# One row of DRAM for each chunk's block products and factors, and one repeated transfer to load it

### What is the reference?

```python
xn = _layernorm(x)
q, k, v = silu(dwconv(xn @ W.T))          # 16 heads of 128; k * 128 ** -0.5
a    = sigmoid(xn @ Wa.T + ba)            # decay of each row of the state
beta = sigmoid(xn @ Wb.T + bb)            # one factor per head and token
def step(St, inp):
    kt, qt, vt, at, bt = inp
    Sk = einsum('bhij,bhj->bhi', St, kt)
    err = Sk - vt
    Sn = at[..., None] * St - (bt[..., None] * err)[..., None] * kt[:, :, None, :]
    ot = einsum('bhij,bhj->bhi', Sn, qt)
    return Sn, ot
...
x = x + s * silu(ffn(xn))                 # s: the normed, gated, projected outputs
```

### What does the change do?

The own products of a chunk and its 32 factors lie in one DRAM row for each batch and head; the row decays lie with the head first. Each of the two is loaded by one transfer whose source is repeated over the partitions, in place of 4 + 4 and 8 transfers. The tiles `gs` and `bet` become one tile `own`. The factors are stored by the first part straight into the new rows, in runs of 32 values.

```diff
+OWNW = NBL * BL * BL + C
 ...
-        "nbeta": (BATCH * H, SEQ), ..., "gown": (NCH, BATCH, H, NBL, BL * BL),
-        "phi": (NB, BATCH, H, D), ...
+        ..., "own": (NCH, BATCH, H, OWNW),
+        "phi": (H, NB, BATCH, D), ...
 ...
             for b in range(BATCH):
-                sp.dma_start(scratch["nbeta"][b * H:(b + 1) * H], beta[:, b * SEQ:(b + 1) * SEQ]).then_inc(stored, 16)
+                sp.dma_start(scratch["own"][:, b, :, NBL * BL * BL:].rearrange("c h t -> h c t"), beta[:, b * SEQ:(b + 1) * SEQ].rearrange("h (c t) -> h c t", t=C)).then_inc(stored, 16)
 ...
-                gown = scratch["gown"].rearrange("(c q) b h k (u n) -> q c b h k u n", q=4, u=BL)
+                gown = scratch["own"][:, :, :, 0:NBL * BL * BL].rearrange("(c q) b h (k u n) -> q c b h k u n", q=4, k=NBL, u=BL)
 ...
-                sp.dma_start(scratch["phi"].rearrange("(f p) b h i -> p f b h i", p=P)[:, :, b, bass.ds(h, 1)].rearrange("p f h i -> p f (h i)"), rows[:, 0:2]).then_inc(r_stored, 16)
+                sp.dma_start(scratch["phi"][bass.ds(h, 1), :, b].rearrange("h (f p) i -> p (h f) i", p=P), rows[:, 0:2]).then_inc(r_stored, 16)
 ...
-    SMALL = 16
+    SMALL = 2
+    OWN = NBL * BL * BL
 ...
-        gs = sb("gs", [P, 2, NBL, BL * BL])
-        bet = sb("bet", [P, 2, C])
+        own = sb("own", [P, 2, OWNW])
 ...
             def load_small(c, slot):
-                for iq in range(QD):
-                    part = slice(iq * BH, (iq + 1) * BH)
-                    sp.dma_start(gs[part, slot].rearrange("p k n -> p (k n)"), scratch["gown"][bass.ds(c, 1)].rearrange("c b h k n -> (c b h) (k n)")).then_inc(small_in[slot], 16)
-                    sp.dma_start(bet[part, slot], scratch["nbeta"][:, bass.ds(c * C, C)]).then_inc(small_in[slot], 16)
-                for u in range(BL):
-                    sp.dma_start(phir[u * H:(u + 1) * H, slot].rearrange("p k b i -> p (k b) i"), scratch["phi"][bass.ds(c * NBL, NBL)].rearrange("n b h i -> h (n b) i")).then_inc(small_in[slot], 16)
+                src = scratch["own"][bass.ds(c, 1)].rearrange("c b h n -> (c b h) n")
+                sp.dma_start(own[:, slot], src.unsqueeze(0).to_broadcast([QD, BH, OWNW])).then_inc(small_in[slot], 16)
+                src = scratch["phi"][:, bass.ds(c * NBL, NBL)].rearrange("h n b i -> h (n b i)")
+                sp.dma_start(phir[:, slot].rearrange("p k b i -> p (k b i)"), src.unsqueeze(0).to_broadcast([BL, H, NBL * BATCH * D])).then_inc(small_in[slot], 16)
 ...
-                g = gs[:, slot, blk].rearrange("p (t u) -> p t u", t=BL)
+                g = own[:, slot, blk * BL * BL:(blk + 1) * BL * BL].rearrange("p (t u) -> p t u", t=BL)
 ...
-                    return link.put(STT(E[:, t], N[:, t], bet[:, slot, blk * BL + t:blk * BL + t + 1], rL[:, t], ALU.mult, ALU.mult))
+                    return link.put(STT(E[:, t], N[:, t], own[:, slot, OWN + blk * BL + t:OWN + blk * BL + t + 1], rL[:, t], ALU.mult, ALU.mult))
```

More of the change, by code:

```diff
@@ L37, in build @@
     more = {
-        "nbeta": (BATCH * H, SEQ), "kqw": (1 + NWIN, P, BATCH, H, 2 * C), "tab": (NCH, P, BATCH, H, TABW),
-        "gram": (NWIN + 3, BATCH, H, BL, UNITS * 2 * BL), "gown": (NCH, BATCH, H, NBL, BL * BL),
-        "phi": (NB, BATCH, H, D), "dec": (BATCH, 1 + NWIN, H, D),
+        "kqw": (1 + NWIN, P, BATCH, H, 2 * C), "tab": (NCH, P, BATCH, H, TABW),
+        "gram": (NWIN + 3, BATCH, H, BL, UNITS * 2 * BL), "own": (NCH, BATCH, H, OWNW),
+        "phi": (H, NB, BATCH, D), "dec": (BATCH, 1 + NWIN, H, D),
     }
```

### What does the profiler show before the change?

The page is one execution under the profiler, slowest core; times in us unless marked ns, Lnnn a source line. Parts: engine busy times, 40 slices in busy tenths (PEclk is TensorE's granted clock), DMA queues, the critical chain, the costliest instruction groups (busy, mean ns, idle before and its releaser), DMA issues. The chain is left out here.

```text
span 6309.4 us, 106173 instructions
## 1 busy us (share of the span) xinstructions
PE 4918.1 (78%) x31348; PEld 3640.7 (58%) x31348; DVE 3937.7 (62%) x10759; ACT 2070.8 (33%) x3423; POOL 2103.2 (33%) x3081
## 2 busy tenths in 40 slices
PE   2777787777477777777777777777776999999998
PEld 1343343334266666666666666666674666666665
DVE  3688888888477766776776777677672333333333
ACT  2576776667111111111111111111112322333331
POOL 0100000000266666666666766766660000000000
PEclk9888898889688888888888888888888999999999
DMA  0477676777544444444444444444433100111100
GB/s 27 139 143 157 143 156 144 151 150 148 142 126 142 126 135 131 138 128 128 143 125 135 131 137 128 129 142 126 135 122 124 34 19 29 40 41 40 41 21 10
DMA packets 982909, 694.72 MB, mean 110 GB/s; under 512 B 763536, under 2 KB 885536, under 8 KB 973856
## 3 DMA queue, kind: packets, MB, share of 16 engines
q1 hardware_dynamic: 982592, 691.28, 41.2%
HBM read 440.93 MB, written 250.13 MB: 110 GB/s over the span
## 5 line engine op out<-in xcount | busy, mean ns | idle before, releaser
L425 PE MATMUL pj<-xnT,w 128*128 128x512 f32 x2048 | 896.1, 598 | 27.9 <-DMA hmask<-in_mask 15.5
L889 POOL TENSOR_TENSOR ST<-ST,dect 128x1024 f32<-128x1024 f32 x252 | 593.5, 2355 | 703.5 <-DMA dect<-scr_dec 703.5
L647 DVE SCALAR_TENSOR_TENSOR acc<-raw,ph,acc 128x2048 f32<-128x2048 f32 x288 | 671.7, 2351 | 108.6 <-ACT acc L527 101.6
L1027 PE MATMUL Kb<-prod,old 128*128 128x128 f32 x2552 | 404.3, 313 | 364.9 <-issue 364.9
L425 PEld LDWEIGHTS pj<-xnT,w 128*128 128x128 f32 x2048 | 392.1, 193 | 511.4 <-issue 475.7
L1198 DVE SCALAR_TENSOR_TENSOR Nb<-Eb,gs,Nb 128x32 f32<-128x32 f32 x2560 | 571.6, 248 | 63.5
L1027 PEld LDWEIGHTS Kb<-prod,old 128*128 128x128 f32 x2552 | 354.7, 218 | 386.9 <-issue 371.6
L962 ACT ACTIVATE Erow<-Tb 128x256 f32<-128x256 f32 x256 | 98.4, 384 | 1305.8 <-DVE Es L1247 1305.8
L1195 DVE SCALAR_TENSOR_TENSOR Eb<-Nb,bet,Eb 128x32 f32<-128x32 f32 x2048 | 510.9, 249 | 18.2
L936 POOL MEMSET Es<- 128x512 f32 x1 | 0.5, 525 | 1452.4 <-POOLq L253 1452.4
L1102 PE MATMUL Wb<-kq,ST 128*128 128x64 f32 x4064 | 483.5, 272 | 1.2 <-DMA kq<-scr_kqw 1.2
(11 more groups left out here) (231 smaller groups left out, 10039.1 us busy)
## 6 DMA issues: line engine op xcount, KB each, us to landing
dect<-scr_dec SPq DMA_DIRECT2D x252, 512.0 KB, 4.0
scr_tab<-tabs SPq DMA_DIRECT2D x32, 3328.0 KB, 16.1
tabt<-scr_tab SPq DMA_DIRECT2D x64, 1664.0 KB, 7.5
scr_kqw<-kqs SPq DMA_DIRECT2D x32, 2080.0 KB, 12.2
kq<-scr_kqw SPq DMA_DIRECT2D x129, 512.0 KB, 4.4
prod<-scr_gram SPq DMA_DIRECT2D x2064, 9.0 KB
phir<-scr_phi SPq DMA_DIRECT2D x512, 64.0 KB, 3.9
scr_o<-o SPq DMA_DIRECT2D x128, 256.0 KB, 2.2
```

What stands on the lines that cost most here:

```text
L425: last = nc.tensor.matmul(pj[:, n], w[:, hh, k, ORDER[j]], xnT[:, k, t0:t0 + NT], start=(k == 0), stop=(k == KT - 1))
L647: ins = STT(out, raw[:, slot, k:k + SEQ], ph[:, hh, TAPS * which + k:TAPS * which + k + 1], out, ALU.mult, ALU.add)
L889: TT(part, part, dect[:, half], ALU.mult).then_inc(decayed, 1)
L1027: last = nc.tensor.matmul(hub(bank, b), old[:, s % 2, (s - lag) % NBL, b], products(b, s, lag, e), start=first, stop=False)
```

### How long did it take before?

| what | value |
|---|---|
| median of 3 runs | 6303.38 us |
| profiled execution, its own time | 6311.25 us |
| span of the trace | 6309.4 us |
| PE (TensorE) busy | 4918.1 us, 78% |
| DVE (VectorE) busy | 3937.7 us, 62% |
| POOL (GpSimd) busy | 2103.2 us, 33% |
| ACT (ScalarE) busy | 2070.8 us, 33% |
| from 2800 to 4800 us: PE, DVE, POOL busy | 1462.79, 1386.54, 1320.51 us of 2000 |
| from 2800 to 4800 us: share of the DMA engines | 0.45 |

### What was expected?

Four unstalled steps, 40.6 us a chunk, were taken to bound the gain. 62 chunks at 6.4 us gave 397 us, with some 10 us from first loads and about 5 us store cost: 5,900 us predicted, 5,840 to 5,995.

### What happened to the run time?

Change in run time: -7.1%.

The changed kernel takes 5856.99 us (median of 4 runs, 5852.93 to 5862.08) beside 6305.26 us of the kernel before, a ratio of 0.9288 (95% interval 0.9271 to 0.9304): 448 us less. The profiled execution took 5852.96 us with a span of 5851.2 us, 458 less than before.

The account below looks back on a forecast made before the run.

Parts of the forecast that it names:

- this path: SyncE's queue in the recurrence: 16 issues become two, decay lands at about 3020.8 not 3027.8, GpSimd waits 3 to 5 us.
- The two issues: SyncE's queue ahead of the state decay: two issues take 1.0 us, so the decay leaves 7.0 us earlier.
- a rest that would stay: GpSimd's wait for the decay: mean 11.4 us above this chunk's 10.00, so some chunks keep a rest; 6.4 us counted.
- 6.4 forecast: Recurrence: gain of 6.4 us for each of the 62 chunks that load ahead, 397 us.
- The bound: Recurrence: four unstalled steps of 10.15 us make 40.6, bounding the gain at 47.6 - 40.6 = 7.0 us a chunk.
- The small terms: First loads of two chunks shrink, some 10 us gained; the factors' store in short runs may cost about 5 us.

Follow-up runs that it names:

- with 7 more: The changed kernel with its row decays by 8 transfers from the old layout, 9 issues in place of 16; 6071.96 us, one run, 0.960 of the kernel before.

### Why the prediction came true, and where its sum was off

**The main cause.** Each chunk of the recurrence ran around a loop: SyncE stored the outputs, issued 16 small loads and a window of 17, and only then the state decay for which GpSimd stood 11.4 us; GpSimd then worked 19.5 us without a wait to the next outputs. With two issues in place of 16 the small operands hold the queue 1.80 us and not 7.98, GpSimd's wait fell to 4.4 us, and a chunk went from 47.8 to 40.6 us; the whole kernel went from 6305 to 5857 us. Putting 14 loads of 32 bytes back ahead of the decay brought the ratio from 0.929 to 0.983. Issuing the decay first in the kernel before, all 16 transfers kept, gave 0.957. So it is the place of the issues in the queue; packets and bytes are not it.

**The forecast named this path rightly.** It said that the decay's late issue stalls GpSimd and one step in four, that 16 issues become two, and that GpSimd would still wait 3 to 5 us. It measured 4.4.

**The two issues were put at 1.0 us and took 1.80.** The price was taken from an issue of 0.37 us that filled 32 partitions from plain rows; the repeated transfers over 128 partitions took 0.62 and 0.64 us each, with pauses between. So this stretch of the queue gave 6.2 us, not 7.0.

**A term was missing: the end of SyncE's loop.** SyncE's loop has two chunks to a turn. At each turn's end, once in two chunks, the queue stood 3.27 us between the window and the decay (3.03 in the median of 16 turns); after the change 0.73. That is 1.2 to 1.3 us a chunk. With 14 unused loads put into an idle stretch of the queue in the changed kernel the 3 us alone came back, a chunk took 1.3 us more, and the ratio was 0.940 in place of 0.929. The forecast had seen that the mean wait of 11.4 us was above the 10.00 of its one chunk, and took the surplus for a rest that would stay. It was this pause: GpSimd waited 13.34 us in the chunk at the turn's end. It went too: hence 7.2 us a chunk measured, for 6.4 forecast, and 448 us for some 400. The two errors, 0.8 us too much and 1.2 to 1.3 left out, go against each other, and 6.4 was a choice between 6.2 and 7.0 and not a sum; that the time came so close is in part luck.

**The bound was the wrong one, with the right number.** The forecast held that four steps of 10.15 us, 40.6 us, bound the chunk. The chunk came to 40.6 us by the loop through the queue: 21.05 us from the store to GpSimd's multiplication by the decay and 19.56 from there to the next store. That the two agree is a coincidence. With the decay issued first in the changed kernel a chunk took 39.05 us and the kernel 5762.66 us, 0.911 of the kernel before. Steps are not all alike: the second and fourth take 9.2 and 9.3 us when nothing stalls, the third 10.15, and after the change some 1.8 us of GpSimd's remaining wait were still paid in the fourth (10.96 us less 9.2).

**The small terms did not show.** The 10 us expected from the first loads of two chunks did not show at the recurrence's start: the first step ended at 1707.8 us before and 1707.3 after. For the factors' store in short runs 5 us were counted; from its issue to the next part's first load it was 4.51 us (180.72 to 185.23) and became 5.84 (180.14 to 185.98).

**What stays open.** Why the queue stands 3 us at the loop's end is not settled. It goes with instructions being loaded there. From 2500 to 4000 us, some 16 turns, the kernel before loaded 77 packets of instructions on one queue, and in the four kernels without the pause, the changed one among them, the same stretch has none (transfers by queue, before: packets, MB, share):

```profile
q14 instruction: 77, 0.63, 0.1%
```

In the turn of the kernel before whose pause runs from 3070.06 to 3073.33 us one of these packets falls between 3071.2 and 3071.6, and from 3071.6 to 3073.3 no queue moves a packet. The pause was there in all four kernels whose SyncE program holds 14 more transfers a chunk than the changed one, in the loop and in the stretch ahead of it, and not with 7 more. 64 more waiting instructions in each turn (1,984 more executed in all) did not bring it, though the kernel before executes only 1,820 more than the changed one. Whether the place of the loop in the program matters, moved by the loads ahead of it, was not tried. The Trainium skill, in "Runtime: NRT & Kernel Launch", section Instruction fetch mechanics, says that a taken branch whose target lies outside the two blocks of instructions held makes the engine fetch it before it can go on. The trace agrees that instructions are loaded where the 3 us stand (the packet at 3071.2 to 3071.6); that the loop's branch causes it, no run here shows.

### What carries over to other kernels?

When one queue issues all loads in program order, look for the load that an engine really waits for, and count what is issued ahead of it: here each microsecond of issue ahead of the decay was about a microsecond of the chunk (5.7 us longer for 5.9 of queue with 14 unused loads), until the loop through the queue was no longer the longest. Issuing that one load first took no further transfer and helped with all 16 loads (0.957 of the time before) and with two (0.911), but the load behind it may then be the late one: with all 16 GpSimd waited 6.9 us for it. A bound taken from a few steps of a stalled trace is only a guess at what is left when the stall goes.

### What did the runs show of the hardware that was not expected?

- The issue of a transfer repeated over 128 partitions took 0.62 to 0.64 us (144 KB and 512 KB), one of 32 bytes 0.23, with 0.33 from one to the next; 512 KB by one such issue held the queue 0.96 us to the next load, by 8 issues 4.3.
- In the turns read, SyncE's queue stood 3.0 to 3.3 us at the end of a loop turn in four kernels and 0.7 in four others, with 214 against 64 or 65 packets of instructions loaded (inside the recurrence 158 before and 7 after the change); 64 waiting instructions more per turn did not bring it.
- TensorE's mean granted clock in the recurrence rose from 0.85 to 0.94 as the stall shrank (0.96 from 2200 to 4000 us with the decay first). While the loop through the queue set the chunk, that is read as no part of the gain: the rows of the loop hold issues, one landing and GpSimd's work, and GpSimd's part took 19.50 us before and 19.56 after. No run held the clock fixed.
